# Expert bias and mask by paired products over half of the rows of the array

### Which function is being tuned?

```python
h = relu(einsum('ts,bsh->bth', adj, x @ Wg0 + bg0))
h = relu(einsum('ts,bsh->bth', adj, h @ Wg1 + bg1))
for p in range(1, 5):            # LSTMs over windows of p positions
    last = lstm_last(Wih[p-1], Whh[p-1], ..., windows(h, p))
    h = h.at[:, arange(nw) * p + p - 1, :].set(last)
# x = x + the above on layernorm(x); then x = x + the below on layernorm(x)
idx = argmax(xf @ router_w.T + router_b, axis=-1)     # one of 32 experts
h = einsum('nd,ndh->nh', xf, W1[idx]) + b1[idx]       # h: 32 wide
h = relu(h)
out = relu(einsum('nh,nhd->nd', h, W2[idx]) + b2[idx])
```

### Which lines change?

The one-hot and the bias table become fp32r. Before, the bias was three bf16 parts in three groups of 32 rows, and a fourth group held the mask, 128 rows for all 32 experts. After, two parts (the bias rounded to fp32r with the mask in it, and the rest) take 64 rows, and 64 more hold the same for the other 16 experts. The bias product over 64 rows runs once in the upper and once in the lower row half of the array, for two units (two banks). `tile_of` hands out the tiles so that unit j and unit j+1 have their experts in different halves. The first layer is always a step of its own now, ahead of the bias. The bias of the second layer and of the router take 64 rows instead of 96. The preparation on ScalarE goes and that on VectorE is two steps. The orders of all four engines are new; that of TensorE is shown.

```diff
-W1_AHEAD = [(0, 0), (0, 1), (NBLOCK - 1, 0), (NBLOCK - 1, 1)]
...
 ORDER = {
     "PE":
-        "warm9 t2 wc t0 t1 u2 t3 u1 u0 u3 y1 y0 y2 z0 z1 y3 a1 a0 z2 X10 a2 z3 X00 a3 X20 X30 X40 X50 Et0 X41 H41  "
-        "Ex0 X51 El0 H51 Eo0 fill4 Ew00 Ew01 Eb00 Eb01 X60 Et1 Eb02 X61 H61 Eb03 Ex1 X62 El1 H62 Eq00 Eo1 Eq01 Eq02  "
-        "Eb10 Eb11 X63 Et2 X64 Eq03 H64 Ex2 Eb12 X65 El2 H65 Eb13 Eo2 Eq10 X66 H66 Eb20 Eq11 Eq12 Eb21 Et3 Eq13 Eb22  "
-        "Eq20 Ex3 Eb23 Eq21 El3 Ew31 Eq22 Ew30 Eo3 Eq23 Eb30 Eb31 Eb32 Eb33 Eq30 Eq31 Eq32 Eq33",
+        "warm9 t2 wc t0 t1 t3 u1 u0 u2 u3 y0 y2 z0 y1 a0 z1 z2 X00 y3 a1 a2 z3 X10 a3 X20 X30 X40 fill4 X50 Et0 X41  "
+        "H41 Ex0 X51 El0 H51 Eo0 Ew00 Ew01 Eb00 X60 Ew02 Et1 X61 H61 Ex1 Ew03 Eb02 X62 El1 H62 Eq00 Eq01 Eq02 Ew10  "
+        "Eq03 Eo1 Ew11 X63 Et2 Eb10 X64 H64 Ew12 X65 Ex2 Ew13 H65 El2 Eb12 Eq10 X66 H66 Eq11 Ew20 Eo2 Ew21 Eb20 Eq12  "
+        "Et3 Eq13 Ew22 Eq20 Ew23 Ex3 Eb22 Eq21 El3 Ew30 Eq22 Ew31 Eo3 Eq23 Eb30 Ew32 Ew33 Eb32 Eq30 Eq31 Eq32 Eq33",
...
-        ones16 = sb("ones16", [3 * E, P], BF16)
+        ones_r = sb("ones_r", [2 * E, P], F32R)
...
-        eb_rest = sb("eb_rest", [3 * E, 2, HE + P + E])
-        eb_part = sb("eb_part", [3 * E, 3, HE + P + E], BF16)
-        eb_cat = sb("eb_cat", [3 * E, HE + P + 2 * E], BF16)
-        b1_sel = sb("b1_sel", [4 * E, E, HE], BF16)
+        eb_cat = sb("eb_cat", [4 * E, HE + P + 2 * E], F32R)
...
-        ohT = sb("ohT", [4 * E, TOK], BF16)
+        ohT = sb("ohT", [4 * E, TOK], F32R)
...
+        def tile_of(j, n):
+
+            return j % QP * (EQ // QP) + j // QP * QP + n
...
-            sp.dma_start(eb_raw[:, :], expert_b_d).then_inc(eb_loaded, 16)
+            sp.dma_start(eb_raw[0:3 * E, :], expert_b_d).then_inc(eb_loaded, 16)
+            sp.dma_start(eb_raw[3 * E:4 * E, :], expert_b_d[0:E, :]).then_inc(eb_loaded, 16)
...
             def mask_experts():
 
-                pool.wait_ge(zeros_made, 1)
-                nc.gpsimd.affine_select(out=b1_sel[:, :, :], in_=zeros[:, 0:HE].unsqueeze(1).to_broadcast([4 * E, E, HE]),
-                                        compare_op=ALU.is_equal, fill=UNPICKED, base=-3 * E,
-                                        pattern=[[-1, E], [0, HE]], channel_multiplier=1).then_inc(mask_made, 1)
+                pool.wait_ge(eb_step, 1)
+                for g in range(QP):
+                    rows = slice(2 * E * g, 2 * E * g + E)
+                    nc.gpsimd.affine_select(out=b1_sel[rows, :, :], in_=eb_cat[rows, 0:HE].unsqueeze(1).to_broadcast([E, E // QP, HE]),
+                                            compare_op=ALU.is_equal, fill=UNPICKED, base=-g * (E // QP),
+                                            pattern=[[-1, E // QP], [0, HE]], channel_multiplier=1)\
+                        .then_inc(mask_made, 1)
+                    pool.wait_ge(mask_made, g + 1)
 
...
+            def first_layer(k, j):
+
+                pe.wait_ge(ew_lo_made, (tile_of(j, QP - 1) * P + P - 1) // (2 * P) + 1)
+                pe.wait_ge(xn2T_lo_ready, k + 1)
+                mid_is_free(k, k * EQ // QP + j)
+                for n in range(QP):
+                    w = slice(W1_AT + tile_of(j, n) * P, W1_AT + tile_of(j, n) * P + P)
+                    three(mid_bank(k, j)[:, n * BLOCK:n * BLOCK + BLOCK], ew_hi[:, w], ew_lo[:, w], xn2T_hi[:, cols(k)],
+                          xn2T_lo[:, cols(k)], n == 0, False, shared=True)
+
             def expert(kind, k, j=None):
                 i = None if j is None else k * EQ // QP + j
                 if kind == "t":
...
                 elif kind == "l":
 
                     pe.wait_ge(const_made, N_CONST)
-                    pe.wait_ge(eb_cat_made, 3)
+                    pe.wait_ge(eb_cat_made, QP)
                     pe.wait_ge(ew_lo_made, 1)
                     pe.wait_ge(xn2T_lo_ready, k + 1)
                     o = misc_ps[:, 0:BTILES * 2 * E].rearrange("p (n e) -> p n e", e=2 * E)
-                    nc.tensor.matmul(o, ones16[:, :], eb_cat[:, RB_AT:RB_AT + 2 * E].unsqueeze(1).to_broadcast([3 * E, BTILES, 2 * E]),
+                    nc.tensor.matmul(o, ones_r[:, :], eb_cat[0:2 * E, RB_AT:RB_AT + 2 * E].unsqueeze(1).to_broadcast([2 * E, BTILES, 2 * E]),
                                      start=True, stop=False)
                     for n in range(BTILES):
                         t = slice(k * BLOCK + n * P, k * BLOCK + n * P + P)
...
                         mm = nc.tensor.transpose(o16[0:4 * E, n * P:n * P + P], oh4[:, n, :], ident16[:, :])
                     mm.then_inc(ohT_ps_ready, 1)
                 elif kind == "w":
-
-                    pe.wait_ge(ew_lo_made, (j * QP * P + QP * P - 1) // (2 * P) + 1)
-                    pe.wait_ge(xn2T_lo_ready, k + 1)
-                    mid_is_free(k, i)
+                    first_layer(k, j)
+                elif kind == "b":
+                    pe.wait_ge(mask_made, QP)
+                    pe.wait_ge(b1_made, QP)
+                    pe.wait_ge(ohT_ready, k + 1)
                     for n in range(QP):
-                        w = slice(W1_AT + (j * QP + n) * P, W1_AT + (j * QP + n) * P + P)
-                        three(mid_bank(k, j)[:, n * BLOCK:n * BLOCK + BLOCK], ew_hi[:, w], ew_lo[:, w], xn2T_hi[:, cols(k)],
-                              xn2T_lo[:, cols(k)], n == 0, False, shared=True)
-                elif kind == "b":
-
-                    pe.wait_ge(b1_made, 1)
-                    pe.wait_ge(ohT_ready, k + 1)
-                    ahead = (k, j) in W1_AHEAD
-                    if not ahead:
-                        pe.wait_ge(ew_lo_made, (j * QP * P + QP * P - 1) // (2 * P) + 1)
-                        mid_is_free(k, i)
-                    for n in range(QP):
-                        o = mid_bank(k, j)[:, n * BLOCK:n * BLOCK + BLOCK]
-                        e = slice((j * QP + n) * EPT, (j * QP + n) * EPT + EPT)
-                        w = slice(W1_AT + (j * QP + n) * P, W1_AT + (j * QP + n) * P + P)
-                        mm = nc.tensor.matmul(o, b1_sel[:, e, :].rearrange("p e h -> p (e h)"), ohT[:, cols(k)],
-                                              start=not ahead, stop=ahead, skip_group_check=ahead)
-                        if not ahead:
-                            mm = three(o, ew_hi[:, w], ew_lo[:, w], xn2T_hi[:, cols(k)], xn2T_lo[:, cols(k)], False, True)
-                    mm.then_inc(mid_ready, 1)
+                        for g in range(QP):
+                            rows, e = slice(2 * E * g, 2 * E * g + 2 * E), (j // QP * QP + n) * EPT
+                            mm = nc.tensor.matmul(mid_bank(k, j + g)[:, n * BLOCK:n * BLOCK + BLOCK],
+                                                  b1_sel[rows, e:e + EPT, :].rearrange("p e h -> p (e h)"), ohT[rows, cols(k)],
+                                                  start=False, stop=True, skip_group_check=True)
+                            if n == QP - 1:
+                                mm.then_inc(mid_ready, 1)
                 else:
 
                     o = acc_ps[:, 0:BLOCK]
                     if j == 0:
                         if k > 0:
                             pe.wait_ge(out_ready, k)
-                        pe.wait_ge(eb_cat_made, 3)
-                        nc.tensor.matmul(o, eb_cat[:, HE:HE + P], ohT[0:3 * E, cols(k)], start=True, stop=False)
+                        pe.wait_ge(eb_cat_made, QP)
+                        nc.tensor.matmul(o, eb_cat[0:2 * E, HE:HE + P], ohT[0:2 * E, cols(k)], start=True, stop=False)
                     pe.wait_ge(hm_lo_ready, i + 1)
                     for n in range(QP):
-                        q, c = j * QP + n, slice(n * BLOCK, n * BLOCK + BLOCK)
+                        q, c = tile_of(j, n), slice(n * BLOCK, n * BLOCK + BLOCK)
                         w = slice(W2_AT + q * P, W2_AT + q * P + P)
                         pe.wait_ge(ew_lo_made, (w.stop - 1) // (2 * P) + 1)
                         mm = three(o, ew_hi[:, w], ew_lo[:, w], hm_hi[i % NHM][:, c], hm_lo[i % NHM][:, c], False, q == EQ - 1)
...
-                elif name == "eb":
-
-                    act.wait_ge(eb_step, 5)
-                    for r in range(3):
-                        rows = slice(E * r, E * r + E)
-                        nc.scalar.copy(eb_cat[rows, 0:RB_AT + E], eb_part[rows, r, :]).then_inc(eb_cat_made, 1)
...
-                    dve.wait_ge(mask_made, 1)
-                    dve.wait_ge(eb_cat_made, 3)
-                    nc.vector.tensor_copy(b1_sel[0:3 * E, :, :], eb_cat[:, 0:HE].unsqueeze(1).to_broadcast([3 * E, E, HE]))\
-                        .then_inc(b1_made, 1)
-                elif kind == "eb":
-
-                    r = u // 2
-                    src = eb_raw[:, :] if r == 0 else eb_rest[:, r - 1, :]
-                    dve.wait_ge(eb_loaded, 16)
-                    if u > 0:
-                        dve.wait_ge(eb_step, u)
-                    if u % 2 == 0:
```

(33 more changed lines are left out.)

### Where does the old version spend its time?

One profiled execution on the slowest core, in us unless ns is written; L12 is line 12 of the kernel. 1 busy time (PEld: TensorE's weight loads), 2 busy tenths in 40 slices (PEclk: granted clock), 3 DMA queues, 4 the chain that ended last, 5 costly groups with the idle time before them and its releaser, 6 DMA issues.

```text
span 91.7 us, 1759 instructions; the slowest of 8 cores (89.7 to 91.7 us)
## 1 busy us (share of the span) xinstructions
PE 84.5 (92%) x577; PEld 75.0 (82%) x577; DVE 61.5 (67%) x171; ACT 51.5 (56%) x124; POOL 32.5 (35%) x76
## 2 busy tenths in 40 slices
PE   4959999999959999879999999999999999999980
PEld 1319988999938878569999998999999988999970
DVE  0326353278775799987928999598897879582820
ACT  0506631599999995867559183628167660605600
POOL 7035992076747935067773003740000003000000
PEclk9999999999999999999999999999999999999999
DMA  1789998910000000000000000000010001000101
GB/s 17 209 221 228 380 337 268 266 64 7 0 4 4 4 0 0 0 0 0 7 0 0 0 0 0 7 0 0 0 36 21 0 4 63 1 0 0 57 0 57
DMA packets 3144, 5.19 MB, mean 57 GB/s; under 512 B 480, under 2 KB 1856, under 8 KB 3008
## 3 DMA queue, kind: packets, MB, share of 16 engines
q1 hardware_dynamic: 2704, 4.70, 17.5%
q10 hardware_dynamic: 432, 0.39, 1.2%
HBM read 4.56 MB, written 0.52 MB: 55 GB/s over the span
## 4 chain that ended last, share of the span: by engine, by line
PE 70%; DVE 13%; DMA 6%; issue 3%; ACT 3%; POOLq 1%; ACTq 0%; POOL 0%; DVEq 0%
PE bank L525 12%; PE bank L526 11%; PE bank L527 11%; DMA x_nat<-in_x_nat 6%; PE bank L560 4%; PE bank L569 4%; PE bank L620 4%; PE bank L659 3%; PE bank L660 3%; PE bank L737 3%; PE bank L555 3%; PE bank L664 3%; ACT gact L849 2%; PE bank L550 2%; PE bank L564 2%
## 5 line engine op out<-in xcount | busy, mean ns | idle before, releaser
L849 ACT ACTIVATE gact<-bank,gbias 128x256 f32<-128x256 f32 (+1 forms) x52 | 21.7, 491 | 11.1 <-PE bank L664 8.5
L896 DVE SCALAR_TENSOR_TENSOR hm_lo<-bank,hm_hi 128x512 fp32r<-128x512 f32 x16 | 10.6, 686 | 1.1 <-ACT hm_hi L869 1.0
L525 PE MATMUL bank<-xn2T_hi,ew_hi 128*128 128x256 f32 x32 | 11.3, 352 | 0.0
L869 ACT ACTIVATE hm_hi<-bank 128x512 fp32r<-128x512 f32 x16 | 9.2, 593 | 3.5 <-PE bank L527 1.8
L421 POOL TENSOR_TENSOR ve<-mv,eps 128x2 f32<-128x2 f32 x8 | 2.0, 245 | 22.3 <-DVE mv L905 22.3
L449 POOL TENSOR_TENSOR x2T<-h_of_p,xT 128x64 f32<-128x64 f32 (+6 forms) x18 | 5.7, 342 | 11.4 <-DVE h_of_p L996 11.4
L525 PE MATMUL bank<-hm_hi,ew_hi 128*128 128x256 f32 x32 | 9.5, 298 | 0.0
L526 PE MATMUL bank<-xn2T_hi,ew_lo 128*128 128x256 f32 x32 | 9.0, 280 | 0.0
L527 PE MATMUL bank<-xn2T_lo,ew_hi 128*128 128x256 f32 x32 | 9.0, 280 | 0.0
L526 PE MATMUL bank<-hm_hi,ew_lo 128*128 128x256 f32 x32 | 9.0, 280 | 0.0
L527 PE MATMUL bank<-hm_lo,ew_hi 128*128 128x256 f32 x32 | 8.9, 279 | 0.0
(11 more groups left out here) (123 smaller groups left out, 232.4 us busy)
## 6 DMA issues: line engine op xcount, KB each, us to landing
lw_raw<-in_lstm_w SPq DMA_DIRECT2D x5, 256.0 KB, 9.5
ew_raw<-in_expert_w SPq DMA_DIRECT2D x1, 1040.0 KB, 11.3
lw_whole<-in_lstm_w SPq DMA_DIRECT2D x2, 256.0 KB, 7.0
xT<-in_xT SPq DMA_DIRECT2D x1, 512.0 KB, 8.1
out_x<-x_nat SPq DMA_DIRECT2D x4, 128.0 KB, 1.8
x_nat<-in_x_nat SPq DMA_DIRECT2D x2, 128.0 KB, 3.8
x_nat<-in_x_nat ACTq DMA_DIRECT2D x2, 128.0 KB, 5.4
adj<-in_adjT SPq DMA_DIRECT2D x1, 256.0 KB, 5.5
```

What stands on the lines that cost most here:

```text
L525: nc.tensor.matmul(o, w_hi, r_hi, start=start, stop=False, skip_group_check=shared)
L849: nc.scalar.activation(gact[:, BUFFER[k], q, 0:N], gate_ps(k, i, q), ACT.Tanh if q == G_ else ACT.Sigmoid, bias=gbias[:, b:b + 1]).then_in ...
L869: nc.scalar.activation(hm_hi[i % NHM][:, :], mid_bank(k, j)[:, :], ACT.Relu).then_inc(hm_hi_ready, 1)
L896: return nc.vector.scalar_tensor_tensor(out=dst, in0=src, scalar=0.0, in1=hi.bitcast(F32), op0=ALU.max, op1=ALU.subtract)
```

### How long did it take before?

| | before |
|---|---|
| time, median of 3 | 93.65 us (93.56 to 94.35) |
| the profiled execution, its time | 93.8 us |
| its span on the slowest core | 91.7 us (cores 89.7 to 91.7 us) |
| TensorE matmuls busy | 84.5 us (92%), 577 products |
| VectorE busy | 61.5 us (67%) |
| ScalarE busy | 51.5 us (56%) |
| GpSimd busy | 32.5 us (35%) |
| bias products of the experts (`L737`) | 32, 0.280 us mean of one |
| copy of the bias into `b1_sel` (`L924`) | 1, 0.711 us |

### What was expected?

TensorE was taken to bound the kernel where the change acts. From 93.65 us, 1.4 us of saved steps went off and 0.3 us for units ready together and later mid buffers came on: 92.5 us, between 91.3 and 94.2 us.

### Faster or slower?

The edit cost 5.5% of the run time.

The changed kernel takes 98.94 us, median of 4 executions (98.42 to 99.39), against 93.61 us (93.37 to 94.35) for the kernel before: a ratio of 1.055, 95% interval 1.048 to 1.063. It is 5.3 us slower. The forecast was 92.5 us.

A forecast was written before the change was run, and what follows sets the result against it.

The forecast's parts named there:

- the two of a pair run at once: On TensorE, two bias products over half of the rows overlap, so that a pair costs one step of 0.12 us.
- 16 steps of 0.12 us would go from TensorE: The 32 bias products, run in pairs, cost 16 steps less on TensorE, 1.9 us.
- The evidence for a free switch: On TensorE, the product over 96 rows begins in the same rhythm as the others, a step of 0.12 us.
- the new order would be worth nothing either way: Lighter preparation may give back a little of TensorE's idle time in 20 to 30 us, the new order lose some: counted nothing.
- the idle 0.95 us from 20 to 30 us: TensorE's idle time in that window, of which lighter preparation on VectorE and ScalarE might give back a little.
- The cut for fillers: Between last LSTM step and last block's transposes TensorE only fills a wait, so 12 of 16 steps count, 1.4 us.
- The way to the other side: Halves do not run at once or the array drains at switches: 94.95 us; slower by over 1% had chance 0.18.
- gaps at half of the switches: A gap of one step at half of the 16 switches around the 8 groups on TensorE adds 1.0 us.

### Why was the prediction wrong?

The forecast was 92.5 us, faster by about 1%; the kernel took 98.94 us, 5.3 us more than before. The main cause of the loss has two parts of like size, each shown by undoing it. The products over 64 rows cost 1.7 to 2.2 us: with all of them over 128 rows the kernel took 96.73 us, and, on top of the first orders put back, 95.69 instead of 97.38 us. From the first transposes of block 0 to the last product they cost 1.9 us in both comparisons. The new orders of TensorE and ScalarE for the first 10 us cost 1.0 to 1.7 us: with the old ones put back the kernel took 97.38 us, with all rows full as well 95.69 instead of 96.73 us, and the kernel before with the new ones alone took 95.54 instead of 93.85 us. Some 2.0 of the 5.3 us stay open.

- **That the two of a pair run at once was right.** The trace shows both products of a pair in progress from the same hundredth of a microsecond.
- **That 16 steps of 0.12 us would go from TensorE was wrong, and it is the step that failed first.** A group of two pairs with the full product behind it takes 0.87 us from the last full product to the second next; the same place with four products over all rows takes 0.71 us, and the forecast had 0.48 us. Going from 128 rows to 64 and back costs about 0.1 us each way, and the second pair begins 0.22 us after the first, almost two steps. The forecast had put these changes at nothing. The Trainium skill has this as a rule ("TensorEngine Tiling (Array Packing)", Tiling Modes, Key Properties): changing the tiling mode, not just the tile, drains the engine. The trace agrees with it as far as starts can show it: the first pair begins 0.21 us after the full product ahead of it, and behind the group the second full product begins 0.23 us after the first, where both steps are usually 0.12 us.
- **The evidence for a free switch was read wrongly.** The forecast took the product over 96 rows, which began in the usual rhythm, as a sign that fewer rows leave no gap. It only showed that 96 rows do not; a product over 64 rows does. The second-layer bias, 96 rows before and 64 after, shows both: 0.24 us with its follower before, 0.53 us after, 0.23 us when put on 128 rows.
- **The eight products without a partner were left out of the sum.** The router's and the second layer's bias went from 96 to 64 rows with the rest and have nothing to run beside. They turned out to be the larger part: with only those eight over 128 rows, and the first orders back, the kernel took 96.32 instead of 97.38 us, 1.06 of the 1.69 us that all forty bring.
- **That the new order would be worth nothing either way was wrong.** The forecast looked at the idle 0.95 us from 20 to 30 us and not at the first 10 us. There the new order puts the transposes of the batch that lands last ahead of products that were ready. TensorE stood for 1.83 and 0.83 us on the slowest core, and the granted clock was 0.51 from 11 to 14 us. With the old first orders put back 1 of 32 cores had a mean clock under 0.99, with the new ones 9 of 32. That the new first orders cost the time is shown; that the fallen clock is the way is not, as in two of four executions the slowest core showed a mean clock of 1.00. In the kernel before with the new first orders, the slowest core showed 1.00 too, and its first 16 products with the weights `wc` took 3.75 us where another core's took 2.02 us.
- **The cut for fillers (12 of 16 steps count, as the rest lies in a wait for other engines) was made on work that grew instead.** By the starts in the trace, making all rows full saves about 3.1 us of steps (an estimate: 8 groups of pairs at 0.16 us and six products alone between full ones at 0.30 us), and the part from block 0's first transposes to the last product became 1.9 us shorter: the rest probably lies in waits. But the stretch between the last LSTM step and the transposes of block 3, a wait for other engines before, became a chain of TensorE alone.
- **The way to the other side was named and sized too low.** It had gaps at half of the switches, 94.95 us. It had neither the eight products without a partner nor the first orders.

What stays open: with both causes undone the kernel still took 95.69 us, 2.0 us above the kernel before. In its profiled execution 0.5 us of that lie in the stretch behind block 0's first transpose (60.7 against 60.2 us), and 1.5 us ahead of it on the slowest cores (30.0 against 28.5 us; on the quickest, 26.9 against 26.4 us), without a fallen clock. The rest of the new order of the first stage and the new preparation both act there. They were not tried one by one; that the preparation can delay the first stage is seen in the changed kernel with the old order of all engines, where two operations on 32 rows took 1.74 us on VectorE ahead of one that TensorE waited 0.7 us for. How the slow products and the standing still share the cost of the first orders is open as well.

### What carries over to other kernels?

Products over half of the rows that run side by side can still lose: here two pairs between full products lost 0.16 us against four full ones, and a product over 64 rows alone between full ones lost 0.30 us. Nor did the second pair win the change back: it came 0.22 us behind the first, where two full products take 0.24 us. Longer rows of pairs were not tried. Before halving the rows of a product, count the switches, and leave products without a partner on all rows. In the first microseconds, keep work that is ready ahead of work that waits for a transfer: 2.7 us of standing still were followed by 3.4 us at half the clock on the slowest core of one execution, and the slowest of eight sets the time. Look at what the products take there as well as at the clock shown.

### What did the runs show of the hardware that was not expected?

- Two products over different row halves were in progress at once, but the next pair began 0.22 us later and each change between 64 and 128 rows added about 0.1 us; products over 96 rows among those over 128 added nothing (a step of 0.12 us).
- A short stand at the start has a long price: moving one unit of 0.4 us in TensorE's order and three copies in ScalarE's made the kernel before 1.7 us slower, and 12 of 32 cores had a mean clock under 0.99 instead of 6 of 112.
- A shown clock of 1.00 is no proof of full pace in the first stage: with it, the same 16 products took 3.75 us on one core and 2.02 us on another of the same execution.
- A subtraction over 32 rows was no cheaper on VectorE than one over 96: two of 32x192 took 1.74 us together at 21 us in one kernel and 0.76 us at 28 us in another, where the kernel before needed 0.34 us for one of 96x192. What made the two places differ was not tried.
